# Four units on pre-scaled ternary weights instead of three, and a new order of the work lists

## The edit

Unit 1 joins the units with scaled weights: its ternary product takes 8 matmuls instead of 4, VectorE writes yout for it in one pass with x3 (output_last for output_rows), and GpSimd's add of unit 1 is gone. The lists of all engines are put in a new order. On SyncE the second half of x of sequence 1 and late_sb are loaded earlier. On VectorE weight_scale and the ternary steps stand ahead of maximum(0, 3), and input_lo(1, 1) behind prob_lo(0, 1). On GpSimd the ternary weights come ahead of the bias adds, halves(2) ahead of both unit_rstd(2, 0) and (2, 1), and output_step and output_added come behind the halves of all units; output_added(0) stands behind unit_rstd(2, 4). On TensorE ternary(0) stands behind hadamard(3).

```diff
-POOL_ADDS = (0, 1)
-SCALED = (2, 3, 4)
+POOL_ADDS = (0,)
+SCALED = (1, 2, 3, 4)
@@ -318,10 +318,10 @@
             both_landed()
             load_x(1, 0)
             load_wf()
+            load_x(1, 1)
             load_ctx()
-            load_x(1, 1)
+            load_late()
             load_cT()
-            load_late()
             store(0)
             store(1)
             store(2)
@@ -438,40 +438,39 @@
             identity()
             input_rstd(0, slice(NH, NT), 2)
             masks()
+            weights_abs_sum()
             input_rstd(1, slice(0, 2), 3)
-            weights_abs_sum()
             input_rstd(1, slice(2, 4), 4)
+            ternary_weights()
             input_with_bias(0, 0)
+            ternary_level(0)
+            weight_rest()
+            value_lo(0)
+            unit_rstd(1, 0)
             input_with_bias(0, 1)
-            value_lo(0)
             input_with_bias(1, 0)
-            ternary_weights()
-            ternary_level(0)
-            unit_rstd(1, 0)
-            weight_rest()
             value_lo(1)
             input_with_bias(1, 1)
-            ternary_level(1)
             unit_rstd(1, 1)
             unit_rstd(1, 2)
             halves(0)
             unit_rstd(1, 3)
             unit_rstd(1, 4)
             halves(1)
+            ternary_level(1)
+            halves(2)
             unit_rstd(2, 0)
-            halves(2)
-            output_step(0)
             unit_rstd(2, 1)
-            output_step(1)
             halves(3)
             halves(4)
+            output_step(0)
+            output_step(1)
             unit_rstd(2, 2)
+            output_step(2)
             unit_rstd(2, 3)
+            unit_rstd(2, 4)
             output_added(0)
-            output_added(1)
-            output_step(2)
             output_step(3)
-            unit_rstd(2, 4)
             output_step(4)
 
         @block.scalar
@@ -612,27 +611,27 @@
             query_hi(0, 1)
             weights_abs()
             value_hi(0, 0)
+            value_hi(0, 1)
             normalise_input(1, 0)
-            value_hi(0, 1)
             normalise_input(1, 1)
+            normalise_input(1, 2)
             input_hi(1, 0)
             exp_bias(0, 0)
-            normalise_input(1, 2)
             normalise_input(1, 3)
             exps(0, 0)
             input_hi(1, 1)
+            exps(0, 1)
+            weight_levels()
+            prob_hi(0, 0)
+            prob_hi(0, 1)
             exp_bias(0, 1)
-            prob_hi(0, 0)
-            exps(0, 1)
-            value_full(1, 0)
-            prob_hi(0, 1)
-            value_hi(1, 0)
             exps(0, 2)
+            exps(0, 3)
             query_hi(1, 0)
             query_hi(1, 1)
-            exps(0, 3)
-            weight_levels()
             prob_hi(0, 2)
+            value_full(1, 0)
+            value_hi(1, 0)
             prob_hi(0, 3)
             value_full(1, 1)
             value_hi(1, 1)
@@ -640,9 +639,9 @@
             exps(1, 0)
             exps(1, 1)
             normalise(0)
-            exp_bias(1, 1)
             prob_hi(1, 0)
             prob_hi(1, 1)
+            exp_bias(1, 1)
             exps(1, 2)
             exps(1, 3)
             normalised_taken(0)
@@ -669,8 +668,8 @@
             quantised_taken(0)
             sums_taken(3)
             quantised_taken(1)
+            sums_taken(4)
             rounding(2)
-            sums_taken(4)
             rounding(3)
             quantised_taken(2)
             rounding(4)
@@ -914,37 +913,37 @@
             input_var(1, 0, slice(0, 2))
             query_lo(0, 0)
             query_lo(0, 1)
+            input_var(1, 1, slice(2, 4))
+            value_lo(0, 0)
             input_shift(1, slice(0, 2), 3)
-            value_lo(0, 0)
+            value_lo(0, 1)
             maximum(0, 0)
-            input_var(1, 1, slice(2, 4))
-            value_lo(0, 1)
+            input_shift(1, slice(2, 4), 4)
             maximum(0, 1)
-            input_shift(1, slice(2, 4), 4)
+            maximum(0, 2)
             ternary_scale()
+            weight_scale()
             input_lo(1, 0)
-            maximum(0, 2)
-            maximum(0, 3)
-            input_lo(1, 1)
-            prob_lo(0, 0)
-            weight_scale()
             value_scale()
             ternary_step(0)
             ternary_step(1)
+            output_scale(0, 0)
+            maximum(0, 3)
+            prob_lo(0, 0)
             prob_lo(0, 1)
-            output_scale(0, 0)
+            input_lo(1, 1)
             query_lo(1, 0)
             query_lo(1, 1)
             attended(0, 0)
+            output_scale(0, 1)
             attended(0, 1)
             attended_stats(0)
             maximum(1, 0)
-            output_scale(0, 1)
             maximum(1, 1)
             prob_lo(0, 2)
             prob_lo(0, 3)
+            shift(0)
             maximum(1, 2)
-            shift(0)
             maximum(1, 3)
             output_scale(1, 0)
             prob_lo(1, 0)
@@ -964,17 +963,17 @@
             shift(2)
             attended(1, 2)
             attended_stats(3)
-            crossed_stats(0)
+            attended(1, 3)
             gated(1)
-            attended(1, 3)
             shift(3)
             attended_stats(4)
             cross_attended(1)
+            shift(4)
             gated(2)
-            shift(4)
+            crossed_stats(0)
+            crossed_stats(1)
+            cross_attended(2)
             quant_scale(0)
-            cross_attended(2)
-            crossed_stats(1)
             crossed_stats(2)
             gated(3)
             gated(4)
@@ -983,11 +982,11 @@
             cross_attended(4)
             crossed_stats(3)
             quant_scale(2)
+            crossed_stats(4)
+            quant_scale(3)
             output_rows(0)
-            quant_scale(3)
-            output_rows(1)
             quant_scale(4)
-            crossed_stats(4)
+            output_last(1)
             output_last(2)
             output_last(3)
             output_last(4)
@@ -1246,34 +1245,34 @@
             value(0, 1)
             scores(0, 0)
             ternary_sums()
+            scores(0, 1)
+            scores(0, 2)
             input_transposes(1, 0)
-            scores(0, 1)
             input_transposes(1, 1)
-            scores(0, 2)
             scores(0, 3)
             input_transposes(1, 2)
             input_transposes(1, 3)
             query(1, 0)
+            value(1, 0)
             prob_transposes(0, 0)
-            value(1, 0)
+            prob_transposes(0, 1)
+            query_by_low_weights(1, 0)
             query(1, 1)
-            query_by_low_weights(1, 0)
-            prob_transposes(0, 1)
+            query_of_low_input(1, 0)
             query_by_low_weights(1, 1)
-            query_of_low_input(1, 0)
             attend(0, 0)
             query_of_low_input(1, 1)
-            attend(0, 1)
             prob_transposes(0, 2)
             value(1, 1)
             prob_transposes(0, 3)
+            attend(0, 1)
             scores(1, 0)
             scores(1, 1)
             scores(1, 2)
             scores(1, 3)
-            attend(0, 2)
             prob_transposes(1, 0)
             prob_transposes(1, 1)
+            attend(0, 2)
             attend(0, 3)
             normalised_transposes(0)
             prob_transposes(1, 2)
@@ -1300,17 +1299,17 @@
             hadamard(1)
             sums_transposes(2)
             gated_context(3)
+            quant_transposes(0)
             gated_context(4)
-            quant_transposes(0)
             hadamard(2)
             sums_transposes(3)
             quant_transposes(1)
-            ternary(0)
             sums_transposes(4)
             hadamard(3)
+            ternary(0)
+            hadamard(4)
+            quant_transposes(2)
             ternary(1)
-            quant_transposes(2)
-            hadamard(4)
             quant_transposes(3)
             ternary(2)
             quant_transposes(4)
```

## The computation

```python
x = x + causal_softmax(q @ k.T / 16) @ v          # q, k, v from layernorm(x)
u = layernorm(x); c = ctx                          # c: 64 x 256 for each sequence
x = x + (gelu(u @ c.T) * (u @ c.T)) @ c
xh = layernorm(x) @ H                              # Hadamard, 256 x 256
s = clip(max|xh| by row, 1e-5) / 7
xq = clip(round(xh / s), -8, 7) * s
wq = ternary(W) * wscale                           # wscale: mean |W| by output row
x = x + xq @ wq.T
```

## The kernel as it stood

| | before |
|---|---|
| median of 3 runs (lowest, highest) | 63.5 us (63.44, 64.92) |
| the profiled execution's own time | 63.88 us |
| span of its slowest core, core 5 (all: 60.8 to 62.2) | 62.2 us |
| granted TensorE clock of core 5, mean | 0.990 |
| busy: TensorE, VectorE, ScalarE, GpSimd | 56.1, 48.5, 42.8, 34.8 us |

### One profiled run, no edit

One profiled execution on the slowest core, in us unless ns is written; L12 is line 12 of the kernel. 1 busy time (PEld: TensorE's weight loads), 2 busy tenths in 40 slices (PEclk: granted clock), 3 DMA queues, 4 the chain that ended last, 5 costly groups with the idle time before them and its releaser, 6 DMA issues.

```text
span 62.2 us, 1334 instructions; the slowest of 8 cores (60.8 to 62.2 us)
## 1 busy us (share of the span) xinstructions
PE 56.1 (90%) x437; PEld 42.6 (69%) x437; DVE 48.5 (78%) x136; ACT 42.8 (69%) x100; POOL 34.8 (56%) x67
## 2 busy tenths in 40 slices
PE   2999979999999999999999999999999999978700
PEld 0335747688886599899748988597587988755400
DVE  1054048979999779999999999999969898996830
ACT  2610084987796876899987999866965978986300
POOL 4006007000808910199988995188298969899800
PEclk9999999999999999999999999999999999999996
DMA  0793754959400000000000000000000000002672
GB/s 0 197 162 76 214 194 136 244 150 271 170 0 0 11 0 0 0 0 11 11 0 0 5 0 0 0 0 0 0 0 0 11 0 0 0 0 79 248 258 90
DMA packets 2614, 3.94 MB, mean 63 GB/s; under 512 B 432, under 2 KB 1072, under 8 KB 2608
## 3 DMA queue, kind: packets, MB, share of 16 engines
q1 hardware_dynamic: 2464, 3.87, 24.1%
q10 hardware_dynamic: 144, 0.00, 0.1%
HBM read 2.82 MB, written 1.05 MB: 62 GB/s over the span
## 4 chain that ended last, share of the span: by engine, by line
PE 38%; DVE 19%; ACT 12%; POOL 11%; DMA 10%; issue 3%; SPq 1%; POOLq 0%; DVEq 0%
PE bank L1001 25%; DMA wq_sb<-in_wq 10%; ACT xn L570 3%; POOL yout L401 3%; PE bank L1151 3%; POOL rstd L391 3%; POOL sums L415 3%; DVE pT_lo L836 3%; DVE oscale L844 2%; PE bank L1059 2%; ACT prob L556 2%; ACT pT_hi L563 2%; ACT L580 2%; PE bank L1178 2%; PE bank L1165 2%
## 5 line engine op out<-in xcount | busy, mean ns | idle before, releaser
L691 DVE BATCH_NORM_STATS2 st<-x 128x6 f32<-128x512 f32 x10 | 6.9, 695 | 5.1 <-DMA x<-in_x 5.0
L363 POOL TENSOR_TENSOR rstd<-var,mhalf 128x2 f32<-128x2 f32 x4 | 2.8, 699 | 14.1 <-DVE var L703 14.1
L1010 PE MATMUL bank<-warm 128*128 128x512 bf16 x14 | 5.8, 577 | 1.2 <-DVE warm L695 1.2
L391 POOL TENSOR_TENSOR rstd<-var,mhalf 128x2 f32<-128x2 f32 (+1 forms) x10 | 6.5, 645 | 0.8
L415 POOL TENSOR_TENSOR sums<-x 128x256 f32<-128x256 f32 (+1 forms) x10 | 5.9, 619 | 0.4 <-DVE x L864 0.3
L1001 PE MATMUL bank<-v_hi,pT_hi 128*128 128x256 f16 x20 | 5.5, 273 | 0.0
L1001 PE MATMUL bank<-v_lo,pT_hi 128*128 128x256 f16 x20 | 5.5, 272 | 0.0
L1001 PE MATMUL bank<-v_hi,pT_lo 128*128 128x256 f16 x20 | 5.5, 272 | 0.0
L408 POOL TENSOR_TENSOR xv<-x,late_sb 128x512 f32<-128x512 f32 x4 | 5.1, 1276 | 0.0
L570 ACT ACTIVATE xn<-x,shift,rstd 128x256 f32<-128x256 f32 x8 | 4.5, 596 | 0.8 <-DVE shift L722 0.8
L556 ACT ACTIVATE prob<-bank,ebias,exp_scale 128x128 f32<-128x128 f32 (+3 forms) x8 | 4.9, 616 | 0.0
(11 more groups left out here) (148 smaller groups left out, 170.9 us busy)
## 6 DMA issues: line engine op xcount, KB each, us to landing
x<-in_x SPq DMA_DIRECT2D x4, 256.0 KB, 3.9
out_y<-yout SPq DMA_DIRECT2D x3, 256.0 KB, 2.4
wk_sb<-in_wk SPq DMA_DIRECT2D x1, 256.0 KB, 3.2
wq_sb<-in_wq SPq DMA_DIRECT2D x2, 128.0 KB, 6.3
wvT_sb<-in_wvT SPq DMA_DIRECT2D x1, 256.0 KB, 5.9
wfT_sb<-in_wffnT SPq DMA_DIRECT2D x1, 256.0 KB, 4.6
ctx_sb<-in_ctx_kv SPq DMA_DIRECT2D x2, 128.0 KB, 4.8
late_sb<-in_late SPq DMA_DIRECT2D x1, 256.0 KB, 4.9
```

Of the source, the lines that this page charges most:

```text
L363: nc.gpsimd.tensor_tensor(rstd0[b][:, tiles], var0[b][:, tiles], mhalf[:, tiles], ALU.pow)\
L391: nc.gpsimd.tensor_tensor(rstd[k][u][:], var[k][u][:], mhalf[:, 0:n], ALU.pow).then_inc(rstd_ready[k], 1)
L691: return nc.vector.bn_stats(dst.rearrange("p i s -> p (i s)"), src[:, first:first + 2, :].rearrange("p i c -> p c i"))
L1010: mm(WF_BANK[:], warm[:, 0:P], warm[:], start=True, stop=True)
```

## Forecast, written ahead of the run

Bounds: GpSimd's waits at the end, VectorE's nearly unbroken work in the attention stage. Gains of 0.5 us (end) and 0.3 us (attention), together 0.8 from 63.5, gave 62.7 us; 8 times in 10 between 61.7 and 64.1.

## Measured

Slower: a run takes 2.6% more time than it did.

| | before | after |
|---|---|---|
| median | 63.7 us | 65.13 us |
| ratio of the runs, 95% interval | | 1.0255 (1.0205 to 1.0306) |
| profiled execution's own time | 63.88 us | 65.33 us |
| span, median of the 8 cores | 61.2 us | 62.55 us |

The account below looks back on a forecast made before the run.

Parts of the forecast that it names:

- GpSimd is no longer what VectorE waits for, and the end comes 0.5 us sooner: Last stage: one GpSimd add goes, the other moves, so VectorE's 0.77 us idle goes; end some 0.5 us sooner.
- 0.3 us of small waits: Last stage, VectorE: about 0.3 us of other small waits would take the place of the 0.77 us idle time.
- The floor that the prediction itself named: Kernel's end: TensorE's last product ends at 58.75 us, a 0.46 us pass follows, so no end much before 59.2.
- the four more matmuls cost nothing at the end: TensorE: four more matmuls cost about 0.4 us where it has pauses, so nothing at the end.
- TensorE feeds the last pass: Kernel's end: VectorE's last tile pass of 0.46 us follows TensorE's last product, which ends at 58.75 us.
- The add for unit 0 moves behind the rstd of unit 4: GpSimd, last stage: the remaining add of x moves behind unit 4's rstd, part of the 0.5 us gain at the end.
- The span was to shrink by 0.8 us: Whole kernel: 0.5 us from the end and 0.3 us from the attention stage, together 0.8 us.
- The attention stage gains 0.3 us: Attention stage: weight scale and ternary steps fill VectorE's two gaps, 0.81 us at most; 0.3 us counted.
- The rival: input_lo(1, 1) stops TensorE: Before sequence 1's scores: about 3 us later, shifts the rest up to 1.5 us; 64.5 us; slower by over 2%: 0.11.

## Afterwards

### Why the prediction was wrong

The main cause of the 2.5% is the late and bunched start of the stores. The new order puts GpSimd's add for unit 0 behind the rstd of unit 4. The store of unit 0 waits for that add, and it heads SyncE's list, so all five stores of 1.05 MB are issued from 1.35 us ahead of VectorE's last pass, where they were spread from 3.30 us ahead of it. The last issue then ends 1.05 us behind that pass in place of 0.36, the DMA engines are full for 2 us at 360 GB/s (core 0), and the end comes 3.58 us behind the pass in place of 2.56: 1.0 of the 1.3 us by which the span grew. Of that 1.0 us about 0.7 is the later end of the last issue, since SyncE needs 2.39 us for five issues back to back; the other 0.3 is the time from there to the end, 2.5 us in place of 2.2.

The runs bear it out. Two kernels with the attention lists of before and the unit change, which differ only in the order of the lists behind the attention stage and of four loads, took 63.06 us with the old order and 64.53 us with the new one; counted from its first q_lo pass, VectorE's last pass ended within 0.1 us of the same moment, and the stretch behind it was 2.48 and 3.88 us. In the changed kernel, with unit 1's store put ahead of unit 0's and nothing else, 0.5 us of the 1.0 came back; with the add put ahead of the rstd, 0.6 us. In the kernel before with the unit change alone (ratio 0.995), holding the stores of units 0 and 1 behind that of unit 2 raised the stretch behind the last pass from 2.5 to 4.0 us and the ratio to 1.023.

Point by point:

- *GpSimd is no longer what VectorE waits for, and the end comes 0.5 us sooner.* The mechanism held: the 0.77 us went. Its size was a little smaller. With the unit change alone VectorE's last pass came 0.35 us sooner and the kernel took 0.995 of the time before: the sum had set 0.3 us of small waits against the 0.77, and a wait for TensorE of 0.29 us did come, but the last four passes also took 0.11 us longer (1.96 us in place of 1.85, core 0). The floor that the prediction itself named, TensorE's last product and one pass of 0.46 us behind it, allowed only 0.4 us. That the four more matmuls cost nothing at the end held: TensorE's last product ended 43.24 us from the mark of the first q_lo pass, and 43.23 before (core 0). In the changed kernel TensorE feeds the last pass, as I had written: its last product ended at 59.06 us on core 5 and the pass began at 59.10.
- *The add for unit 0 moves behind the rstd of unit 4.* This is the step that failed, and the one that cost most. I judged it by what VectorE waits for and ended the sum at VectorE's last pass. The add's other reader is the store. What stands behind the last pass was taken as fixed, and it was not: 2.56 us became 3.58. The span was to shrink by 0.8 us and grew by 1.3; of these 2.1 us this step is 1.0, the attention stage 0.9 and the smaller gain at the end 0.2.
- *The attention stage gains 0.3 us.* This step failed too: the stage lost about 0.6. The two gaps of VectorE were filled, but maximum(0, 3) and input_lo(1, 1) came about 3 us later, ScalarE stood 1.01 us for the first and TensorE 0.43 us for the second, and q_lo of sequence 1 started 0.85 us later. With the four attention lists put back VectorE's last pass came 0.58 us sooner.
- *The rival: input_lo(1, 1) stops TensorE.* It named a real pause and, by accident, nearly the right time (64.5 us, measured 65.1); but this pause is the smaller share. And it isn't the whole of the 0.6 us: with VectorE's passes for sequence 1 put ahead of the ternary steps the pause went, and VectorE waited 1.03 us for GpSimd instead, whose bias adds and rstd stood behind the ternary weights. The attention loss lies in the lists of several engines together; how it divides among them stays open.

The four loads that changed places are not shown to matter: the first q_lo pass starts at 14.4 us in both kernels. They weren't tried alone.

### What to carry to other kernels

When a pass moves later in an engine's list, look up every reader of its result, the stores above all: end the sum at the last landing and not at the last compute pass. The stores of SyncE's list started in list order, so the first in such a list should be the first that is ready, and early output should leave while the engines still work: here 0.72 of the 1.05 MB left when no engine had anything else to do. When work fills a gap, ask what it pushes back: here 0.8 us of gaps were filled and 1.4 us of another gap opened.

### What the runs showed of the hardware

Stores issued back to back landed more slowly each. Spread out, as before, a store's issue took 0.33 to 0.42 us on SyncE and its landing 2.1 to 2.5 us (median 2.4) on core 5; issued back to back, in the changed kernel, 0.35 to 0.54 us and 2.2 to 3.1 us (median 2.8).

VectorE's pass for oscale on two values a partition took as long as GpSimd's pass beside it still had to run. The timeline of VectorE in the changed kernel, core 5:

```profile
23.46 1.26 DVE L843 TENSOR_SCALAR oscale<-prinv,v_scale,ones 128x2 f32<-128x2 f32 x1
...
29.71 0.29 DVE L843 TENSOR_SCALAR oscale<-prinv,v_scale,ones 128x2 f32<-128x2 f32 x1
...
33.99 0.15 DVE L842 RECIPROCAL prinv<-psums 128x2 f32<-128x2 f32 x1
34.18 0.58 DVE L843 TENSOR_SCALAR oscale<-prinv,v_scale,ones 128x2 f32<-128x2 f32 x1
```

And that of GpSimd:

```profile
23.42 1.27 POOL L420 TENSOR_TENSOR tern<-tern_p,tern_n 128x512 f16<-128x512 f32 x1 [5.26 <-DVE tern_n L796]
...
32.23 2.50 POOL L408 TENSOR_TENSOR xv<-x,late_sb 128x512 f32<-128x512 f32 x2
```

The pass at 23.46 ended at 24.72 and GpSimd's at 24.69; that at 34.18 ended at 34.76 and GpSimd's at 34.73; the pass at 29.71, when GpSimd had been idle for over a microsecond and its next pass began at 29.87, took 0.29 us. In the kernel before three of the four passes ended 0.02 to 0.03 us behind GpSimd's in the same way. The passes for shift on one value a partition, beside the same adds of GpSimd (32.69 to 33.01 us), took 0.32 us for two. The Trainium skill, page "GPSIMD Engine Reference", section "Key points", says that GpSimd shares its SBUF interfaces with VectorE and that they contend when VectorE runs in a 2-port mode or has two SBUF inputs; "VectorE: DVE Perf Modes", section "What auto-detection actually checks", gives such a mode to passes with a single source, both ends in SBUF and an even or equal outermost size. The rows of oscale agree with both. The reciprocal of two values a partition right ahead of one of them (33.99 us, 0.15 us) ran beside the same add of GpSimd and wasn't held, though its source and destination lie in SBUF too; so these rows show the hold for the pass for oscale alone. Against 0.29 us a pass, the four passes for oscale on core 5 lost 1.7 us of VectorE before and 1.3 us in the changed kernel, so the hold isn't what made the changed kernel slower.
